# Norms of chunks 8 to 11 earlier, constants by parts, iota on GpSimd, and another order of the last relus in a retention block

**Trace summary.** How to read it: one execution, slowest core, us unless ns; L and a number is a source line. 1 busy time by engine, 2 the same in 40 slices (tenths; PEclk the granted TensorE clock), 3 DMA queues, 4 the chain that set the end, 5 groups by cost and what they waited for, 6 DMA issues and landing times.

```text
span 365.2 us, 7749 instructions; the slowest of 8 cores (360.4 to 365.2 us)
## 1 busy us (share of the span) xinstructions
PE 316.8 (87%) x2721; PEld 167.1 (46%) x2762; DVE 244.2 (67%) x514; ACT 160.3 (44%) x261; POOL 81.6 (22%) x121
## 2 busy tenths in 40 slices
PE   0056799799999999999999999999989998999883
PEld 0052345345544556554544445445644454555451
DVE  0574668204687988746578543898777868888954
ACT  1241366663233546744100244015352577767761
POOL 8100019622001020001300200024229993000000
PEclk9999999899999999999999999999999999999955
DMA  6999969999999770000964498339981333599755
GB/s 154 235 170 254 198 215 130 155 169 164 204 221 158 118 108 13 2 2 0 128 105 65 80 170 258 65 59 139 233 322 19 71 70 68 166 272 252 227 217 230
DMA packets 44644, 53.74 MB, mean 147 GB/s; under 512 B 28543, under 2 KB 28799, under 8 KB 44480
## 3 DMA queue, kind: packets, MB, share of 16 engines
q0 software_dynamic: 14416, 27.66, 44.4%
q1 hardware_dynamic: 29616, 24.15, 24.2%
q10 hardware_dynamic: 576, 1.45, 1.5%
HBM read 60.20 MB, written 8.39 MB: 188 GB/s over the span
## 4 chain that ended last, share of the span: by engine, by line
PE 60%; DVE 13%; DMA 11%; issue 7%; ACT 5%; POOL 2%; DVEq 1%; SPq 0%; ACTq 0%; POOLq 0%
PE ps_a L999 26%; PE ps_a L988 12%; DMA wq_sb<-wq 9%; PE ps_b L1152 4%; PE ps_a L1152 3%; PE ps_b L1021 2%; DVE st L436 2%; PE psY L1072 2%; ACT qf L720 2%; PE psY L1063 2%; DMA xa<-x 2%; POOL ybf L789 1%; PE psM L934 1%; DVE hT L323 1%; ACT hT L636 1%
## 5 line engine op out<-in xcount | busy, mean ns | idle before, releaser
L988 PE MATMUL ps_a<-hT,wq_sb 128*128 128x512 bf16 x246 | 60.4, 395 | 9.3 <-DVE hT L338 4.4
L999 PE MATMUL ps_a<-wv_sb,hT 128*128 128x512 bf16 x241 | 57.7, 380 | 2.2 <-issue 2.1
L999 PE MATMUL ps_a<-wk_sb,hT 128*128 128x512 bf16 x249 | 56.8, 379 | 1.2 <-DVE kt L425 0.6
L436 DVE TENSOR_TENSOR st<-ps_b,kb_sb 128x512 bf16<-128x512 f32 x64 | 41.1, 684 | 24.3 <-PE ps_b L1021 24.2
L669 ACT CAST vt<-ps_a 128x512 bf16<-128x512 f32 x32 | 18.8, 586 | 85.1 <-PE ps_a L999 85.1
L988 PEld LDWEIGHTS ps_a<-hT,wq_sb 128*128 128x128 bf16 x256 | 24.9, 100 | 39.7 <-issue 16.3
L789 POOL DMA_DIRECT2D ybf<-wm x32 | 17.5, 567 | 96.0 <-DMA xa<-x 42.8
L999 PEld LDWEIGHTS ps_a<-wk_sb,hT 128*128 128x128 bf16 x256 | 24.4, 98 | 28.9 <-issue 1.5
L999 PEld LDWEIGHTS ps_a<-wv_sb,hT 128*128 128x128 bf16 x256 | 22.6, 98 | 26.3
L425 DVE TENSOR_TENSOR kt<-ps_a,kf_sb 128x512 bf16<-128x512 f32 x32 | 22.0, 686 | 13.6 <-PE ps_a L999 13.0
L627 ACT ACTIVATE qf<-ps_a,kf_sb 128x512 bf16<-128x512 f32 x24 | 16.5, 688 | 31.6 <-PE ps_a L988 31.6
(11 more groups left out here) (171 smaller groups left out, 459.0 us busy)
## 6 DMA issues: line engine op xcount, KB each, us to landing
xa<-x SPq DMA_DIRECT2D x18, 512.0 KB, 8.2
ybf<-wm POOLq DMA_DIRECT2D x32, 256.0 KB, 13.5
out<-xa SPq DMA_DIRECT2D x7, 512.0 KB, 2.9
wq_sb<-wq POOLq DMA_DIRECT2D x8, 256.0 KB, 32.4
wk_sb<-wk POOLq DMA_DIRECT2D x8, 256.0 KB, 19.0
wv_sb<-wv POOLq DMA_DIRECT2D x8, 256.0 KB, 26.7
hT<-wm POOLq DMA_DIRECT2D x8, 256.0 KB, 10.3
wq_sb<-wo POOLq DMA_DIRECT2D x1, 2048.0 KB, 17.2
```

The lines of the kernel that those rows point to most:

```text
L436: done(v.tensor_mul(st[c % 2][:, 1024 * gg + 512 * rnd:1024 * gg + 512 * (rnd + 1)], ps_b[:, 512 * gg:512 * (gg + 1)], mask), ("S", c, rnd))
L988: mm = t.matmul(ps, wq[:, 1024 * h + 128 * dc:1024 * h + 128 * (dc + 1)], hT[c % 3][:, 512 * dc:512 * (dc + 1)], start=(dc == 0), stop=(dc ...
L999: mm = t.matmul(ps, hT[c // 4 % 3][:, 512 * dc + 128 * i:512 * dc + 128 * (i + 1)], w[:, 4096 * h + 512 * dc:4096 * h + 512 * (dc + 1)], s ...
```

**Timings so far.**

| what | value |
|---|---|
| median of three runs | 365.53 us (364.52 to 368.23) |
| the profiled execution's own time | 366.75 us |
| its span on the slowest core (core 4) | 365.2 us |
| spans of the other cores | 360.4 to 362.8 us |
| TensorE busy | 316.8 us (87%) |
| VectorE busy | 244.2 us (67%) |
| ScalarE busy | 160.3 us (44%) |
| chain that ended last, TensorE | 60% |
| chain that ended last, DMA | 11% |
| in it, the transfers of `wq` | 33.64 us, from 8.05 us on |
| TensorE's last wait for `wq` | 1.16 us, ended at 41.8 us |

**Computes.**

```
mod = silu(c) @ wmod                      # six vectors: sa, ca, ga, sb, cb, gb
ga, gb = sign * max(|.|, 0.25)
h = layernorm(x) * (1 + ca) + sa          # x: 2048 x 1024 on each core
q, k, v = h @ Wq.T, h @ Wk.T, h @ Wv.T    # 16 heads of 64
attn[t, s] = q[t] . k[s] * gamma_h ** (t - s) / 8   for s <= t, else 0
y = groupnorm(attn @ v)                   # over time and the head's 64 channels
x = x + ga * (y @ Wo.T)
h = layernorm(x) * (1 + cb) + sb
s = h @ Win + bin                         # 64 values
g = sum_m relu(s * W1 + b1) * W2 + b2
x = x + gb * (g @ Wout + bout)
```

**Change tried.** The sums of chunks 8 to 11 are taken behind blocks 6 to 9 in place of 9 to 12, and their transposes stand behind blocks 10 to 13 in place of 12 to 14. Block 13 then scales group 2 in place of block 14. The constants `kf` are loaded in three parts: 41 of 425 columns at the start, the rest once block 15 is done. The iota is written by GpSimd and no longer loaded. K of group 0 goes by halves of the weight. The modulation products 4 to 7 move four to eight blocks back, and the fold of the shift into the second half's bias from block 63 to block 80. In the tail the output of chunk 15 goes behind 12 and 13, and chunk 14's relus stand in one row.

```diff
-MOD_AT = {4: 35, 5: 38, 6: 43, 7: 45}
+MOD_AT = {4: 40, 5: 43, 6: 49, 7: 53}
...
-        for kind in "kv":
-            seq += [(kind, c, h) for c in range(4 * g, 4 * g + 4) for h in range(2)]
+        if g == 0:
+            seq += [("k", c, h) for h in range(2) for c in range(4)]
+        else:
+            seq += [("k", c, h) for c in range(4 * g, 4 * g + 4) for h in range(2)]
+        seq += [("v", c, h) for c in range(4 * g, 4 * g + 4) for h in range(2)]
...
-NORM_AT = {1: 4, 2: 5, 3: 6, 5: 7}
-NORM_AT.update({9 + i: 8 + i for i in range(4)})
+NORM_AT = {1: 4, 2: 5, 3: 6, 5: 7, 7: 9, 8: 10, 9: 11}
 NORM_AT.update({POS["k", 4, 0] - 1 + 2 * i: 12 + i for i in range(4)})
+ROOT_AT = {n + (n > 6 and n < 24): c for n, c in NORM_AT.items()}
+ROOT_AT[7] = 8
 SCALE_AT = {n + 1: c for n, c in NORM_AT.items()}
+SCALE_AT[7] = 8
 
 HTURN_AT = {4: (4,), 5: (5,), 6: (6, 7)}
-HTURN_AT.update({12: (8,), 13: (9,), 14: (10, 11)})
+HTURN_AT.update({10: (8,), 11: (9,), 12: (10,), 13: (11,)})
...
-AFFINE_AT = {6: (1, 0, 8), 14: (2, 0, 8)}
+AFFINE_AT = {6: (1, 0, 8), 13: (2, 0, 8)}
...
-LAST = (8, 9, 10, 11, 15, 12, 13, 14)
+LAST = (8, 9, 10, 11, 12, 13, 15, 14)
...
# VectorE
                 if kind == "k":
+                    if c == 0 and h == 0:
+                        v.wait_ge(S["s_late"], 32)
...
+                if n == 6:
+                    ln_a(8)
...
-                if n == 63:
+                if n == 80:
...
# ScalarE
-            sc.dma_start(kf_sb[:], kf_d[:, :]).then_inc(S["s_kf"], 16)
+            sc.dma_start(kf_sb[:, K_GSC:K_BD], kf_d[:, K_GSC:K_BD]).then_inc(S["s_kf"], 16)
...
-                if n in NORM_AT:
-                    ln_sd(NORM_AT[n])
+                if n in ROOT_AT:
+                    ln_sd(ROOT_AT[n])
...
-            relu(6, 4, 6)
+            relu(6, 4, 8)
             relu1(15, 0, 4, "a_r15")
-            relu(6, 6, 8)
+            ffn_g6()
             ffn_g1(15)
-            relu1(14, 0, 2, "a_r14")
-            ffn_g6()
-            relu1(14, 2, 8, "a_r14")
+            relu1(14, 0, 8, "a_r14")
             ffn_g1(14)
...
# GpSimd, behind the issues of wq
+            g.iota(iota_sb, [[1, 512]], 0, 0, allow_small_or_imprecise_dtypes=True
+                   ).then_inc(S["p_io"], 1)
...
# SyncE
                 if c == 8:
-                    s.dma_start(iota_sb, io_d[:, :]).then_inc(S["s_io"], 16)
                     s.wait_ge(S["s_wq5"], 16)
...
-            s.wait_ge(S["t_blk"], 26)
+            s.wait_ge(S["t_blk"], 16)
+            s.dma_start(kf_sb[:, 0:K_GSC], kf_d[:, 0:K_GSC]).then_inc(S["s_late"], 16)
+            s.dma_start(kf_sb[:, K_BD:K_END], kf_d[:, K_BD:K_END]).then_inc(S["s_late"], 16)
+            s.wait_ge(S["t_blk"], 30)
...
# TensorE
-                if n == 66:
-                    t.wait_ge(S["d_seq"], vm["sbw"])
...
             mod(10)
+            t.wait_ge(S["d_seq"], vm["sbw"])
             t.wait_ge(S["d_seq"], vm["gs"])
+            t.wait_ge(S["s_late"], 32)
...
-            ffn_mid1(15)
             ffn_mid6()
-            ffn_out(15)
+            ffn_mid1(15)
             ffn_out(12)
             ffn_out(13)
+            ffn_out(15)
             ffn_mid1(14)
             ffn_out(14)
```

More of the change, by code:

```diff
@@ L42, in _consts @@
     k[:, K_BD:K_BD + 128] = ((s[:, None] // 64) == (s[None, :] // 64)) / 64.0
-    iota = np.tile(np.arange(512, dtype=np.float32)[None, :], (128, 1))
     tri = np.triu(np.ones((128, 128), dtype=np.float32)) * 0.125
@@ L46, in _consts @@
     ident = np.eye(128, dtype=np.float32)
-    return (k.astype(np.float32), iota,
+    return (k.astype(np.float32),
             np.concatenate([np.tile(tri, (1, 4)), id2, ident], axis=1).astype(ml_dtypes.bfloat16))
@@ L98, in build_nc @@
     nc = bass.Bass("TRN2", target_bir_lowering=False)
-    kf, iota, kb = _consts()
+    kf, kb = _consts()
     def din(name, shape):
@@ L114, in build_nc @@
     kf_d = nc.inline_tensor(kf, name="c_f").ap()
-    io_d = nc.inline_tensor(iota, name="c_i").ap()
     kb_d = nc.inline_tensor(kb, name="c_b").ap()
@@ L256, in build_nc @@
     sem_names = (
-        ["s_small", "s_kb", "s_kf", "s_io", "s_win", "s_wout", "s_wo"]
+        ["s_small", "s_kb", "s_kf", "p_io", "s_late", "s_win", "s_wout", "s_wo"]
         + [f"s_wm{k}" for k in range(12)] + ["s_wm1b"]
@@ L659, in _ @@
                     if j == 0:
-                        sc.wait_ge(S["s_io"], 16)
+                        sc.wait_ge(S["p_io"], 1)
                     sc.activation(tabq[:, 512 * j:512 * (j + 1)], iota_sb, AF.Exp, bias=0.0,
@@ L748, in ffn_g6 @@
             def ffn_g6():
-                sc.wait_ge(S["t_g"], 8)
+                sc.wait_ge(S["t_g"], 7)
                 sc.wait_ge(S["t_o"], 10)
@@ L754, in ffn_g1 @@
             def ffn_g1(t):
-                sc.wait_ge(S["t_g"], 7 if t == 15 else 9)
+                sc.wait_ge(S["t_g"], 8 if t == 15 else 9)
                 sc.wait_ge(S["t_o"], 12)
@@ L1183, in ffn_out @@
             def ffn_out(tt):
-                t.wait_ge(S["a_g"], {12: 8, 13: 8, 14: 9, 15: 7}.get(tt, tt // 2 + 1))
+                t.wait_ge(S["a_g"], {12: 7, 13: 7, 14: 9, 15: 8}.get(tt, tt // 2 + 1))
                 if tt == 0:
@@ L1239, in ffn_mid1 @@
                 if tt == 14:
-                    t.wait_ge(S["a_r14"], 2)
+                    t.wait_ge(S["a_r14"], 1)
                 else:
@@ L1277, in _ @@
             ffn_in14()
+            ffn_mid6()
             ffn_mid1(15)
-            ffn_mid6()
-            ffn_out(15)
             ffn_out(12)
             ffn_out(13)
+            ffn_out(15)
             ffn_mid1(14)
```

**Estimate beforehand.** TensorE was taken as the bound, running almost without a gap except at the turn to query group 2. The terms 4.3 + 1.0 + 0.8 - 0.5 gave a 5.6 us gain, to 360.0 us (range 357.5 to 363.3).

**After the run.** New time over old: 0.9851, so faster.

The kernel took 360.81 us after the change and 365.65 us before it (medians of four runs each). The ratio is 0.9851, with a 95% interval of 0.9816 to 0.9886, so it is 1.5% faster. Timed again beside the experiments, it took 361.32 us against 368.6 us, a ratio of 0.979 (0.9755 to 0.9824). The profiled execution took 360.76 us, with a span of 359.2 us on core 0, now the slowest; the others have 355.2 to 358.4 us.

A forecast was written before the change was run, and what follows sets the result against it.

The forecast's parts named there:

- The wait at group 2: At the turn from query group 1 to 2, TensorE's 2.62 us idle and 1.7 us half-clock loss go: 4.3 us.
- The start: At the start, set by the wq transfers, some 197 KB of the constants' 218 KB leave, worth 0.96 us.
- The products and k by halves: Products moved by five blocks and the halves of k: priced at nothing, as TensorE hardly waits there either way.
- The strongest way that was named: Chunk 8 late (about 2 us, half clock 1.7 us), gate products stalling k's transposes 3 us: time near 366.5 us.
- The tail: At the end, chunk 14's relus, done eight in a row right after chunk 15, end about 0.8 us sooner.
- VectorE's statistics of chunk 8: Before scaling group 1, VectorE takes chunk 8's statistics and may wait for its transfer: a loss of 0.5 us.

**Why the prediction came out near, and where a step of it failed.**

The forecast was 360.0 us (357.5 to 363.3) and a gain of 5.6 us; 360.81 us and 4.84 us were measured.

**What made the kernel faster.** Before, ScalarE loaded the exponential's table (1.28 us) and made an entry before it copied the last transposed chunks of group 2, TensorE waited 2.62 us, and on six of eight cores its next matmuls ran at half clock. Copying ahead of the load, with norms up to three blocks sooner, takes 4.05 us off this place: q of group 1 to k of group 0 fell from 37.26 to 33.21 us. This is by far the largest part of the 4.84 us that the time fell by. But on the chips of the experiments this gain reached the end only because two later pieces were moved too, the gate products and the loads of chunks 12 to 15. Without them TensorE, now 5 us sooner, runs into weights that are still on their way. With the norms alone the ratio was 0.9997. With the gate products put back it was 0.9986, and TensorE waited up to 5.7 us for the first product's weights. With only the loads of chunks 12 to 15 put back to block 26 it was 0.9961, and TensorE waited up to 3.4 us for the v weights. The whole change, timed again, had 0.979 and none of these waits. (Each ratio stands beside the kernel before on its own chip; three chips were used. Why the whole change gained more when it was timed again, 0.979 against 0.9851 at first, isn't shown. On one of the three chips, with only the constants, the iota and the time of the loads of chunks 12 to 15 changed, four cores waited 1.0 to 2.7 us for the first gate product's weights, and in the first profile of the kernel before only one did, for 0.8 us.)

**The wait at group 2, forecast at 4.3 us: right**, with 4.05 us measured. The forecast gave 2.6 us to the wait and 1.7 us to the half clock behind it. The two cores at full clock gained 2.85 us, and the half clock cost the six others 1.15 to 1.4 us more. The mechanism was right too: the copies moved ahead of the table load, with nothing else, bring the wait from 2.62 to 0.78 us. The Trainium skill ("ScalarE: Activation LUTs", What ACT_TABLE_LOAD costs) gives about 1.28 us for the load, and the trace agrees. To this it adds a drain of about 1.38 us, which doesn't show here: the first entry started 1.30 us after the load did (kernel before, core 4).

```profile
65.53 1.28 ACT L661 ACT_TABLE_LOAD   x1
66.83 0.72 ACT L661 ACTIVATE tabq<-gbc,kf_sb 128x512 bf16<-128x512 f32 x1
```

**The start, forecast at 0.96 us for bytes that leave it: met in one pair of profiles, smaller in others.** It was 0.95 us on the median core, but the cores of one execution differ by up to 2.4 us there. On the two chips where kernels with and without these bytes ran side by side, the medians differ by 0.6 us (50.8 us with the constants alone, 51.4 us with the table load alone) and by 0.3 us (51.05 us with the whole change, 51.4 us with the products alone). The constants alone had a ratio of 0.9967 (0.9934 to 1.0).

**The products and k by halves, priced at nothing, because TensorE hardly waits there either way: this step failed.** The old wait was small only because TensorE was late itself. Two things were missed. From k of group 0 to q of group 3 every core but one lost 1.55 us. The products' new places cost 1.8 us there (84.8 us with the products alone), since three steps of 0.69 us on VectorE for each gate product now hold up the norms of chunks 12 to 15; k by halves gives 0.3 us back. And these places, with the later loads of chunks 12 to 15, which the prediction didn't name, protect the 4.05 us: without the one or the other, 3.4 to 5.7 us of waiting for weights come back on the worst core. The strongest way that was named, a stall of 3 us by the gate products, was of the right kind, and half the size.

**The tail, forecast at 0.8 us for chunk 14's relus done in one row: too large, and read from rows that didn't carry it.** The median core gained 0.22 us. The forecast was read on core 4 of the kernel before, the one at half clock in the tail (granted clock 0.53):

```profile
345.00:365.00 20.00, 12.60 (x68) 6.86 (x68) 11.09 (x15) 9.19 (x23) 0.00 (x0) 0.53 0.61 237
```

There the relus ended at 357.37 us, 0.68 us before the product that needs them, which followed TensorE's own work without a wait. So on that core the relus weren't what held it up, and relus done sooner alone would have gained nothing. On core 7, at full clock, chunk 14's relus and the product behind them stood so before:

```profile
353.72 2.19 ACT L743 ACTIVATE qf<-psM,b1f,sm_sb 128x128 bf16<-128x128 f32 x6
...
356.05 0.61 PE L1245 MATMUL psM<-qf,dg 128*64 128x128 bf16 x8 [0.31 <-ACT qf L743]
```

And so after, core 7:

```profile
347.28 2.88 ACT L750 ACTIVATE qf<-psM,b1f,sm_sb 128x128 bf16<-128x128 f32 x8
...
350.30 0.61 PE L1254 MATMUL psM<-qf,dg 128*64 128x128 bf16 x8 [0.83 <-ACT qf L750]
```

From the start of chunk 15's half, at 338.73 before and 333.19 after, the relus end 17.18 us on before and 16.97 us on after: 0.21 us. ScalarE has the same work to do in either order, and only the gaps between its pieces went.

**VectorE's statistics of chunk 8, forecast as a loss of 0.5 us: hardly seen.** TensorE's wait at q of group 1 stayed at 0.44 to 0.57 us, with 0.15 us more on two cores. In later runs single cores waited longer, 1.88 us at most (with the norms alone).

**Why the sum came out near all the same.** The missed loss of 1.55 us met a gain of 1.75 us that wasn't forecast: 0.8 us from the fold of the shift, taken out from ahead of a k block, and the rest, as far as the traces show, from the clock in one modulation product. The fold's part returns in every run. From q of group 3 to the output projection the shortest core took 98.33 us or more in all runs with the fold behind block 63, and 97.6 us in all with it behind block 80. The clock's part is scatter: product 10 took 3.0 to 3.5 us on four cores before and on one after, and nothing in the change touches it. So that the sum came within 0.8 us of the measured gain is in part luck. The times are those of the slowest core, and hold scatter of the same kind: the stretch from chunk 15's half to the last product took 22.2 us on core 4 before and 20.7 us on core 0 after, against medians of 18.7 and 18.5 us.

**What to carry to other kernels.**

A wait that is taken out early moves the engine forward against everything that arrives by its own clock, so ask of every later transfer how much slack it has once the engine comes that much sooner; a small wait in the old trace is slack used up, not slack left. A load that is issued sooner needn't land sooner, if it stands behind others on a full queue. When a queue is full (a DMA share of 1.0), a load that isn't urgent belongs behind the urgent one's landing, even if it goes out on another queue. Read terms of a tail on a core at full clock, not on the slowest one.

**What the runs showed of the hardware that wasn't expected.**

- The same four loads of 512 KB, issued about 7 us sooner on SyncE's queue, lengthened the slowest v weight's way on GpSimd's queue from 31.5 to 39.2 us on core 0 (the two runs were on different chips; on the chip of the 39.2 us, with the loads late, it was 30.4 us).
- Behind long waits for weights TensorE often ran at half clock, but not always. Product 4 took 3.57 us after a wait of 5.60 us, 1.89 us after one of 3.15 us, and 2.82 us after one of 2.22 us. Product 10 took 3.45 us on one core and 1.89 us on another in the same execution, with no wait at all ahead of it on either.
